# Causal mask of the row maxima added by matrix multiplies, with one plain maximum instruction per bank

**Trace summary.** The page is one execution under the profiler, slowest core; times in us unless marked ns, Lnnn a source line. Parts: engine busy times, 40 slices in busy tenths (PEclk is TensorE's granted clock), DMA queues, the critical chain, the costliest instruction groups (busy, mean ns, idle before and its releaser), DMA issues.

```text
span 584.4 us, 7897 instructions; the slowest of 8 cores (567.3 to 584.4 us)
## 1 busy us (share of the span) xinstructions
PE 415.3 (71%) x2806; PEld 230.7 (39%) x2806; DVE 339.7 (58%) x956; ACT 212.2 (36%) x408; POOL 71.8 (12%) x161
## 2 busy tenths in 40 slices
PE   2706979978679876698957658746078677398886
PEld 2401233313123334463214248613025444298785
DVE  6807535787645776623366396392086660477766
ACT  1300434515234321226511400103025666087765
POOL 3240043000000020007000100102023321000000
PEclk9955567958755778789886788887557997588999
DMA  7944300000000000000000100222600200000000
GB/s 221 188 131 165 97 17 6 12 1 6 1 1 5 1 1 2 6 1 2 5 6 1 57 0 1 38 64 55 161 28 4 76 5 4 3 1 1 2 2 9
DMA packets 14930, 20.25 MB, mean 35 GB/s; under 512 B 4511, under 2 KB 12831, under 8 KB 13984
## 3 DMA queue, kind: packets, MB, share of 16 engines
q1 hardware_dynamic: 14892, 19.76, 13.0%
HBM read 11.82 MB, written 5.34 MB: 29 GB/s over the span
## 4 chain that ended last, share of the span: by engine, by line
PE 43%; DVE 26%; DMA 11%; ACT 7%; issue 6%; SPq 5%; POOL 1%; ACTq 0%; DVEq 0%; POOLq 0%
PE PS L791 7%; PE PS L852 6%; PE PS L715 5%; DMA QT<-NMT 4%; DVE NMA L1299 3%; PE PS L758 3%; DMA KT<-key_parts 2%; DVE PROD L1387 2%; PE PS L875 2%; PE PS L845 2%; DMA KT<-scalar_parts 2%; DVE X L1436 2%; SPq L574 2%; PE PS L763 2%; DVE SCR L1368 2%
## 5 line engine op out<-in xcount | busy, mean ns | idle before, releaser
L1027 ACT ACTIVATE PB<-PS 128x1024 f32<-128x1024 f32 (+3 forms) x128 | 107.5, 861 | 146.2 <-PE PS L791 103.3
L715 PE MATMUL PS<-KT,QT 64*128 64x512 bf16 (+3 forms) x256 | 83.5, 435 | 68.8 <-DMA KT<-key_parts 21.2
L1296 DVE CUSTOM_DVE_ANT_0 CSV<-PS,CAUSAL 128x128 f32<-128x128 f32 (+3 forms) x128 | 57.0, 488 | 52.8 <-PE PS L715 51.8
L1299 DVE TENSOR_REDUCE NMA<-PS 128x1 f32<-128x512 f32 x96 | 61.9, 685 | 42.3 <-PE PS L715 42.0
L715 PEld LDWEIGHTS PS<-KT,QT 64*128 64x128 bf16 x256 | 19.9, 98 | 138.5 <-issue 54.6
L791 PE MATMUL PS<-PB,VA 128*32 128x128 f32 (+3 forms) x896 | 72.9, 433 | 0.8 <-ACT OT L1055 0.5
L758 PE MATMUL PS<-QT,KT 64*128 64x512 bf16 (+3 forms) x192 | 47.4, 392 | 8.3 <-DMA QT<-NMT 4.5
L1158 ACT ACTIVATE HMF<-PS,COLS 128x256 f32<-128x256 f32 x64 | 32.0, 501 | 28.7 <-PE PS L918 28.6
L852 PE MATMUL PS<-PROD,PK 128*128 128x128 f32 x256 | 35.0, 307 | 4.0 <-DVE PROD L1387 4.0
L852 PEld LDWEIGHTS PS<-PROD,PK 128*128 128x128 f32 x256 | 34.3, 221 | 5.4 <-issue 4.6
L1521 DVE TENSOR_TENSOR HML<-HMF,HMH 128x256 fp32r<-128x256 f32 x64 | 26.1, 424 | 17.0 <-ACT HMH L1161 16.6
(11 more groups left out here) (252 smaller groups left out, 704.6 us busy)
## 6 DMA issues: line engine op xcount, KB each, us to landing
KT<-key_parts SPq DMA_DIRECT2D x6, 384.0 KB
CSV<-w SPq DMA_DIRECT2D x2, 1024.0 KB, 8.6
key_parts<-KP SPq DMA_DIRECT2D x4, 384.0 KB, 3.5
PK<-small SPq DMA_DIRECT2D x1, 1125.5 KB, 16.3
CSV<-rope SPq DMA_DIRECT2D x1, 1024.0 KB, 12.0
key_parts<-KP SPq DMA_DIRECT2D x4, 256.0 KB, 3.6
query_parts<-QP SPq DMA_DIRECT2D x2, 384.0 KB, 7.0
QT<-query_parts SPq DMA_DIRECT2D x2, 384.0 KB
```

What stands on the lines that cost most here:

```text
L715: mm(PS[:, bank_of(x), 0:wide], QT[r:r + 64, h, 2 * q + r2, P * i:P * i + P], KT[r:r + 64, c, 2 * q + r2, 0:wide], start=True, stop=True). ...
L1027: A(PB[:, n % 6, :, q0:512], PS[:, at:at + 2, q0:512], ACT.Exp, scale=scale).then_inc(s[f"exp_done{l}"], 1)
L1296: V.tensor_tensor_reduce(spill, PS[:, b, 0:wide], CAUSAL[:, 512 - wide:512], 1.0, LOWEST, ALU.add, ALU.max, dst)\
L1299: V.tensor_reduce(dst, PS[:, b, 0:wide], AX.X, ALU.max).then_inc(s[f"vector_read{l}"], 1)
```

**Old kernel.**

- median of 3 runs: 583.95 us (581.32 to 586.33)
- profiled execution, slowest core: 584.4 us span (cores: 567.3 to 584.4)
- TensorE busy: 415.3 us (71%)
- VectorE busy: 339.7 us (58%)
- ScalarE busy: 212.2 us (36%)
- GpSimd busy: 71.8 us (12%)
- mean granted TensorE clock, core 0: 0.780
- chain that ended last: PE 43%, DVE 26%, DMA 11%, ACT 7%, issue 6%

**Reference program.**

```python
def _L0_attn_ref(x, Wq, Wk, Wv, Wo):          # x: (2, 1024, 128)
    q = (x @ Wq.T).reshape(B, S, H, Dh)       # H = 16, Dh = 8
    k = (x @ Wk.T).reshape(B, S, H, Dh)
    v = (x @ Wv.T).reshape(B, S, H, Dh)
    q, k = _rope(q, k)
    scores = jnp.einsum('bqhd,bkhd->bhqk', q, k) * scale
    causal = jnp.triu(jnp.ones((S, S), dtype=bool), k=1)
    scores = jnp.where(causal, -jnp.inf, scores)
    attn = jax.nn.softmax(scores, axis=-1)
    out = jnp.einsum('bhqk,bkhd->bqhd', attn, v).reshape(B, S, H * Dh)
    return out @ Wo.T

h = _layernorm(x) * (1 + ca) + sa
x = x + ga * _L0_attn_ref(h, ...)
h = _layernorm(x) * (1 + cb) + sb
x = x + gb * _L0_ffn_ref(h, ...)              # attention over the heads of a token, then a mixture of 8 experts
...
x = x + ga * _L1_attn_ref(h, ...)             # second attention, no mask
x = x + gb * _L1_ffn_ref(h, ...)              # four rounds of a mixture of 4 experts
```

**Change tried.** The mask goes to TensorE, and two narrow chunks share a bank.

After the product of a chunk that holds the diagonal, a second multiply of the identity with the 128 x 128 mask in bf16 is accumulated on the chunk's last 128 columns. VectorE reads every chunk with the same plain maximum. Chunks of 128 and 256 keys of two heads are written side by side to one bank and read by one instruction, which gives two maxima. The custom instruction's written copy of the masked scores is gone. The order of the work is computed with the new list of chunks: 160 in place of 192 in the first attention. The second attention keeps its chunks.

```diff
 def chunks_of(l, h):
+    if l:
+        return [(0, c, (r2,), a, 512, False) for c in range(S // 512) for r2 in range(2) for a in range(2)]
     out = []
-    for i in range(GT if l == 0 else 1):
-        keys = P * (GT * h + i + 1) if l == 0 else S
+    for i in range(GT):
+        keys = P * (GT * h + i + 1)
         for c in range((keys + 511) // 512):
-            for r2 in range(2):
+            wide = min(512, keys - 512 * c)
+            for pair in ([(0, 1)] if wide <= 256 else [(0,), (1,)]):
                 for a in range(2):
-                    out.append((i, c, r2, a, min(512, keys - 512 * c), l == 0 and 512 * (c + 1) >= keys))
+                    out.append((i, c, pair, a, wide, 512 * (c + 1) >= keys))
     return out
...
-            at += cost_max(c[4])
+            at += cost_max(len(c[2]) * c[4])
...
-        CAUSAL = sb("CAUSAL", [P, 512])
+        CAUSAL = sb("CAUSAL", [P, P], BF16)
...
                     r = 64 * a
-                    mm(PS[:, bank_of(x), 0:wide], QT[r:r + 64, h, 2 * q + r2, P * i:P * i + P],
-                       KT[r:r + 64, c, 2 * q + r2, 0:wide], start=True, stop=True).then_inc(s[f"mx_full{l}"], 1)
+                    b = bank_of(x)
+                    for k, r2 in enumerate(pair):
+                        last = mm(PS[:, b, wide * k:wide * k + wide], QT[r:r + 64, h, 2 * q + r2, P * i:P * i + P],
+                                  KT[r:r + 64, c, 2 * q + r2, 0:wide], start=True, stop=not diagonal)
+                        if diagonal:
+                            end = wide * k + wide
+                            last = mm(PS[:, b, end - P:end], IDB[:, :], CAUSAL[:, :], start=False, stop=True)
+                    last.then_inc(s[f"mx_full{l}"], 1)
...
-                    dst = (NM if not two else (NMA, NMB)[c])[:, v % 2, a, r2, i:i + 1]
+                    dst = (NM if not two else (NMA, NMB)[c])[:, v % 2, a, pair[0]:pair[-1] + 1, i]
                     dve.wait_ge(s[f"mx_full{l}"], full_at)
                     b = bank[l][x]
-                    if diagonal:
-
-                        spill = CSV[:, 512 * (k % 2):512 * (k % 2) + wide]
-                        if k > 2:
-                            dve.wait_ge(s[f"vector_read{l}"], k - 2)
-                        V.tensor_tensor_reduce(spill, PS[:, b, 0:wide], CAUSAL[:, 512 - wide:512], 1.0, LOWEST, ALU.add, ALU.max, dst)\
-                            .then_inc(s[f"vector_read{l}"], 1)
-                    else:
-                        V.tensor_reduce(dst, PS[:, b, 0:wide], AX.X, ALU.max).then_inc(s[f"vector_read{l}"], 1)
+                    blocks = PS[:, b, 0:len(pair) * wide].rearrange("p (r n) -> p r n", n=wide)
+                    V.tensor_reduce(dst, blocks, AX.X, ALU.max).then_inc(s[f"vector_read{l}"], 1)
...
-            Q.memset(CAUSAL[:, 0:384], 0.0)
             pool.wait_ge(s["small_loaded"], 16)
-            Q.tensor_copy(CAUSAL[:, 384:512], PK2[:, K_MQ:K_MQ + P])
+            Q.tensor_copy(CAUSAL[:, :], PK2[:, K_MQ:K_MQ + P])
```

More of the change, by code:

```diff
@@ L700, in row_maxima @@
                     q, h = UNITS[v]
-                    i, c, r2, a, wide, _ = chunks_of(l, h)[n]
+                    i, c, pair, a, wide, diagonal = chunks_of(l, h)[n]
                     if n == 0:
@@ L1272, in _ @@
             rest(0, 3)
-            dve.wait_ge(s["masks_ready"], 1)
             def attention(l):
@@ L1281, in maximum @@
                     cs = chunks_of(l, h)
-                    i, c, r2, a, wide, diagonal = cs[n]
+                    i, c, pair, a, wide, _ = cs[n]
                     k = counts[l][x][0]
```

**After the run.** Change in run time: +2.3%.

The changed kernel takes 599.6 us (median, 598.0 to 604.67) against 584.35 us (581.32 to 586.33) for the kernel before: the ratio is 1.0227, with a 95% interval of 1.0167 to 1.0286. It is slower by about 13 us (0.0227 x 584.35; the medians lie 15 us apart), beyond the upper end of the predicted range. Every ratio here is taken over the executions in which no group of cores ran slower than the others, so it can differ a little from the quotient of the medians.

What follows compares the result with a forecast made beforehand. In the first attention, turns of TensorE (the fuller engine) and VectorE over three banks set the end. TensorE's added work put 7 us on the path, less 4 us likely gain: 3 us slower, 587 us, range 577 to 596.

Steps and rivals of the forecast that it cites:

- The step on TensorE's added work: First attention, TensorE: 128 added mask multiplies of 128 columns, each with a weight load, 13.4 us, estimated at 16 us.
- The step on what hides: About a third to a half falls in TensorE's idle time, some behind VectorE's waits; 7 us on the path.
- The clock: TensorE's mean clock is under full speed: with the wait for each product, a reason for 16 us over 13.4.
- The step on the pairs: VectorE's reads of narrow chunks: 32 pairs give 3 us; thirty-two fewer bank waits may give 1 us.
- The step on the plain maximum: Accumulator read, 0.08 us, leaves the other 64 chunks: 5 us if all of it counted, 2 us counted.
- The way to the other side: TensorE's bank waits set the pace: added work hides, reads give 6 us, denser ring 3; 575 us. Over 1% faster: 0.22.

**Why the prediction was wrong.**

The prediction was 587 us (577 to 596), three us slower; measured was 599.6 us against 584.35, a ratio of 1.0227 (1.0167 to 1.0286). The direction was right, the size was not. The step that failed most is the price of the added mask multiplies on TensorE: 16 us of work and 7 us on the path were forecast, and the masks cost about 28 us. A second step failed the other way: the pairs of narrow chunks and VectorE's shorter reads were given 4 us together, and gained 14 us. That the direction came out right is the difference of these two errors.

The parts of the kernel are named by four events here: the first product of the maxima, the first product of the scores, and the *first* and *second denominators*, where VectorE inverts the softmax sums of the first and of the second half of the queries. Busy and idle times of these parts are means of the eight cores of one profiled execution.

**Main cause: a full-height multiply between half-height ones.** The products of the maxima have 64 rows of weights, the identity of the mask has 128. With all 128 masks kept in number and columns but cut to 64 rows (half of the queries then have no mask in their maxima), the kernel took 570.9 us, 0.9786 of the kernel before (0.9701 to 0.9872); with no masks at all 570.0 us (0.9755). So the masks cost 4.7%, about 28 us, and nearly all of that is their height, not their work. In the timeline at half clock a 256-column product with a whole mask takes 0.54 us, since the mask's weights start to load only 0.32 us after the product began and the next product follows 0.22 us after the mask; with a half-height mask it takes 0.32 us, the weights loading beside the product. Two 512-column products in the two row groups (the two halves of TensorE's rows, which can work side by side) took 0.39 us from their start to the next multiply; with masks between they take 1.52 us.

**The step on TensorE's added work** took 0.105 us per mask from a place where two masks stand in a row behind two products, at full clock, and made 16 us of it. It priced the instruction and not the place: at the scores two masks share one change of height, at the maxima each mask has a change before and one behind. From the first maxima to the second denominators TensorE's recorded busy time is 46 us longer in the changed kernel than in the one without masks (8.9, 26.4 and 10.6 us in its three parts), not 16, though this also holds what the lower clock added to other multiplies; with half-height masks it is 5.7 us longer. With the masks grouped by two behind two products, whole and complete, the kernel took 582.8 us, a ratio of 1.0014 (0.9971 to 1.0058): 12 us of the loss came back from the order of the same multiplies.

**The step on what hides** put a third to a half of the added work into TensorE's idle time, and more behind VectorE's waits, and so let 7 of 16 us count. The share of idle time was not far off, but there was far more work to hide. Against the kernel without masks TensorE's idle time fell by 13.8 us of the 46 (from 4.3 to 0.1 us before the first scores, from 7.6 to 2.8 us up to the first denominators, from 32.9 to 28.1 us up to the second), and the three parts became 32 us longer. In the first half of the queries the idle time was nearly used up: the 61 masks between the first scores and the first denominators made that part 93.3 us instead of 71.7, 0.35 us each. Behind it the 36 masks that are left cost 5.8 us (156.5 less 150.7), 0.16 us each: there about half of the work was hidden, as the step had it.

**The clock** had no term of its own; it was a reason to round 13.4 us up to 16. Between 60 and 120 us the mean granted clock was 0.75, 0.81 and 0.81 of full speed in stretches of 20 us before, and 0.55, 0.66 and 0.58 after; with half-height masks 0.68, 0.82 and 0.76, with grouped masks 0.72, 0.81 and 0.90. So it falls with the alternation and comes back without it. It makes part of the loss: a 512-column product and its mask took 0.76 us at half clock and 0.48 us at full clock in the changed kernel. How the 28 us divide between uncovered loads and the clock that went with them was not measured apart.

**The row groups** are the smaller part. With half-height masks and all chunks of one row group ahead of those of the other, so that neighbouring products of the maxima could not run side by side, the kernel took 577.3 us (0.9891, 0.9814 to 0.9969) against 570.9 us: about 6 us, with intervals that overlap.

**The step on the pairs** gave them 1 us for fewer waits for a bank and 3 us for shorter reads. They are worth about 16 us: with the plain maximum alone the kernel took 585.4 us (1.0036), with the pairs as well and no masks 570.0 us (0.9755). With the masks in place they are worth 1.8% (610.5 us, 1.0406, with one head per bank, against 1.0227). The 3 us of reads were right: VectorE's busy time from the first maxima to the second denominators fell from 152.8 to 149.6 us. The rest is TensorE's. Between the two denominators, where the pairs gain 12.7 us, its waits for VectorE's read of a maximum, often behind feed-forward instructions of 2.29 us, fell from 20.3 to 14.8 us, its idle time as a whole from 35.8 to 32.9 us, and its busy time from 127.6 to 117.8 us for the same multiplies, at a mean granted clock of 0.87 in place of 0.79. Most of the gain there thus came with the clock, for which the sum had no term; what raised the clock stays open. I had read the idle time of VectorE before the maxima as a sign that its reads were off the path; in the stretches where it was late, TensorE waited for it.

**The step on the plain maximum** counted 2 us for the accumulator read that goes away. The plain maximum alone gave nothing (1.0036, 1.0004 to 1.0069): at 384 columns both instructions start every 0.47 us when one follows the other, the accumulator read lying beside the next one.

**The way to the other side** that the prediction named was 575 us, 9 us faster, if denser banks give back more and TensorE's added work falls into idle time. The gain of the denser banks was real and larger, 14 us; the condition on TensorE's work was not met, and that decided.

**What to carry to other kernels.**

Price an added multiply by its neighbours: a 128-row multiply among 64-row ones cost its columns plus about 0.11 us on either side here, with its weight load uncovered, so put such multiplies together, or give them the rows of their neighbours. Where two engines take turns over a few banks and one of them has long instructions in between, the number of bank turns can matter more than the time of each (here 160 turns in place of 192 gained 2.8%, the shorter reads being 3 us of it): look for the longest waits for the bank's reader, and at the granted clock beside them, as here more of the gain came with the clock than as shorter idle time. A change with several parts can hide a good one behind a bad one; here the pairs with half-height masks are 2% faster than the kernel before (0.9786), and with none 2.5% (0.9755). The last also asks whether the mask is needed in the maxima at all: a maximum over more keys only shifts the exponent, and the shift cancels in the division unless it is so large that the sums underflow. How large it may get for other inputs no run here shows.

**What the runs showed of the hardware.**

The recorded busy time does not tell the clock. In the changed kernel core 0 was busy for 20.00 of 20 us in three stretches running (60 to 120 us), each at a granted clock of 0.50; between 80 and 100 us core 3 was busy for 20.00 of 20 us as well, at 0.76; and with half-height masks core 0 was busy for 19.46 us of the same stretch, at 0.83. The Trainium skill, TensorE: Matmul & The Clock Gate, Part 1, says that "the default state is throttled, and activity releases the throttle". The rows agree in part. On core 0 of the changed kernel TensorE was idle for 15.40 us up to its first product of the maxima at 42.26 us, and the granted clock was 0.50 between 35 and 42 us, where no multiply is recorded. But it stayed at 0.50 up to 120 us under an engine recorded as busy, and in the first 10 us of the span the profile has it at 1.00 with 0.79 us of multiplies; so the busy column of the profile is not to be read as that activity.

A change between 64-row and 128-row weights costs nearly the same time at either clock level: about 0.23 us at half clock and 0.21 us at full clock for the way in and out. This is an estimate: in the changed kernel a 512-column product with its whole mask took 0.76 us at half clock and 0.48 us at full clock, and 640 columns at the rate of the half-height masks (384 columns in 0.32 us at half clock) would take 0.53 and 0.27 us.

64-row weights load beside a running 64-row product even of the same row group: with half-height masks the load of a mask's weights and the product that the mask is added to both start at 51.50 us, on core 0, and both use the same 64 rows. Between whole and half-height masks lie 4.4% of the kernel's time, 1.0227 against 0.9786.
